# Pixel matmuls of two steps issued one behind the other, a transform unit moved into the fill, and another last reduction, in a fused spectral and 3x3 convolution

## The chip, the cores and the metric

One Trainium2 chip, all 8 NeuronCores. Each core takes one of the 8 images and runs the same program; no core talks to another. The time is that of the slowest core, in microseconds of device time, as the median of several runs.

## The reference, cut to what matters

```python
# x: (8, 256, 256, 64) float32
def _gn(v, G=32, eps=1e-5):                     # group norm over height, width and 2 channels
    g = v.reshape(B_, H_, W_, G, C_ // G)
    m = jnp.mean(g, axis=(1, 2, 4), keepdims=True)
    s = jnp.var(g, axis=(1, 2, 4), keepdims=True)
    return ((g - m) / jnp.sqrt(s + eps)).reshape(v.shape)

def _L0(u):                                     # spectral convolution, 64 x 32 modes kept
    u_ft = jnp.fft.rfft2(u, axes=(1, 2))
    top = einsum('bxyi,ioxy->bxyo', u_ft[:, :32, :32, :], w_pos)
    bot = einsum('bxyi,ioxy->bxyo', u_ft[:, h - 32:, :32, :], w_neg)
    return jnp.fft.irfft2(out_ft, s=(h, w), axes=(1, 2))

x = x + _L0(_gn(x))
x = x + conv3x3(_gn(x))                         # 64 -> 64 channels, stride 1, pad 1
```

## The kernel before

The kernel has three phases on each core. Phase A reads the image and takes its forward transform. Phase M streams 64 blocks of mode weights of 1 MB each from memory and multiplies them with the modes, for 32 values of ky. Phase B takes the inverse transform, adds the image, normalizes and convolves, and writes the result.

**End of phase M.** For each ky, PE writes two PSUM banks; VectorE (DVE) masks them (L723) and sums 8 or 16 groups of 64 columns into the modes `om` (L726). For the last ky, `pick_last` masks and reduces the two banks apart (L736, L739) and adds the two sums (L742). Then PE crosses and turns the last modes (L621, L635), and phase B begins behind a barrier. While PE waits for weights near the end, `keep_running` issues matmuls whose result nobody reads (L582).

**Phase B, fill.** Eight transform units `over_kx(d)` (L953, 16 weight loads and matmuls in the trace for 8 in the program, since float32 runs as two) write `T_BANKS[d]` and the next bank. `take_t(d)` copies them to `th`: units in `T_ACT` wholly on ScalarE (ACT, four copies, L1074), the others half on ACT (two copies) and half on DVE (two copies, L1192). In the first four units every second matmul has a one-column matmul ahead of it (L949, `PAUSE`). `over_ky(h)` (L973, 4 matmuls, 8 in the trace) makes step h, which is 8 rows of pixels, in two PSUM banks; there are 32 steps. DVE adds the image (`add_pixels`, L1202), GpSimd (POOL) forms four combinations of neighbouring columns (`first_parts` in two halves for step 0, then `parts(h)` for h = 1 to 31, three instructions L1283, L1284, L1285), ACT scales them into float16 (`high_first`, `high`, L1083, L1089) and DVE makes the float16 remainder (`low_first`, `low`, L1207, L1212). PE fills its waits there with matmuls that nobody reads (L1018).

**Phase B, blocks.** 33 output blocks. Block k has four `product`s (L1005, 24 matmuls), in the order `ORDER = (1, 0, 2, 3)`; it needs `low(k)`. Between the second and the third product PE makes the pixels of step k + 4, and in blocks 2 and 5 a transform unit too. ACT and DVE per block:

```python
plus_minus(k)                     # ACT, then high(k + 2)
join_sides(k - 1); low(k + 1)     # DVE
join_sums(k); add_pixels(k + LEAD)
```

The order on each engine is that of the code; semaphores join the engines. The pixel steps use one pair of banks (0, 1) from step 4 on, so step h waits until DVE has added step h - 1. `parts(h)` needs `add_pixels(h)`, and `high(h)` needs `parts(h)`. So the last steps are: `parts(31)` on POOL, `high(31)` on ACT, `low(31)` on DVE, block 31 on PE.

Of the kernel before, what the change touches and what calls it, by code (L numbers as in the profile page):

```python
# [522 lines left out]
def phase_m(nc, w_all, cst_in, late_consts_in, ps, cst, con, ident, ones, taps, mean0, dev0, room, late, xc, om, oc, terms, stat, w_in):  # L523
# [23 lines left out]
    with ExitStack() as ctx:  # L547
# [145 lines left out]
        def _(dve):  # L693
# [35 lines left out]
            def pick_last(n):  # L729

                reduced = (om[:, :, :, 0, n], row[:, :].rearrange("p (a o) -> p o a", a=2))
                for k in range(NBK):
                    g = NBK * n + k
                    dve.wait_ge(o_done, g + 1)
                    mask = con("block_mask")[:, KI * k:KI * (k + 1)].unsqueeze(2).broadcast_to([P, KI, C])
                    nc.vector.tensor_tensor(picked[:, n % 2, k, :, :], ps[:, M0 + g % BANKS, :].rearrange("p (i o) -> p i o", i=KI),  # L736
                                            mask, ALU.mult).then_inc(o_evac, 1)
                    dve.wait_ge(o_evac, g + 1)
                    nc.vector.tensor_reduce(reduced[k], picked[:, n % 2, k, :, :].rearrange("p i (a o) -> p o a i", a=2),  # L739
                                            AX.X, ALU.add).then_inc(last_reduced, 1)  # L740
# [586 lines left out]
```

## Time and profile before

| | before |
|---|---|
| time, median of 3 runs | 502.36 us (501.9 to 503.47) |
| the profiled execution: its time | 505.42 us |
| its span, slowest core (core 2) | 503.6 us |
| spans of all cores | 500.2 to 503.6 us |
| phase B of core 2 | begins at 269.3 us |
| PE busy | 409.0 us, 81% of the span |
| DVE busy | 405.7 us, 81% |
| POOL busy | 228.4 us, 45% |
| ACT busy | 177.2 us, 35% |
| mean granted TensorE clock, core 2 | 0.887 |

Times in the trace count from the span's start. Busy shares are means over phases with different limits: POOL's 45% is nearly all from phase B, which takes 47% of the span. An instruction's duration includes time in which it stands at its engine and can't go on.

### The profile page before, as it was taken

Reading aid. Unit: us, or ns where it says so; the run is one execution under the profiler, and the core shown is the slowest. Engines: PE = TensorE matmul, PEld = TensorE weight load, DVE = VectorE, ACT = ScalarE, POOL = GpSimd, SP = SyncE. Lnnn points to the kernel's source line nnn. Section 1 sums busy time; section 2 is a strip of 40 time slices with the busy share of each in tenths; the row PEclk is TensorE's granted clock in tenths of the full one; section 3 lists DMA queues with packets and bytes.
Section 4 is the critical chain, followed back from the end, with each engine's and each line's share of the span. In section 5 each row is a group of like instructions: output and inputs, shape, how many; then the busy total and the mean of one; then the engine's idle time right before and its main releaser. Section 6 shows DMA issues by size and latency. Waiting matters only on the chain. (4 is left out here: it accounts for less than half of the span.)

```text
span 503.6 us, 5977 instructions; the slowest of 8 cores (500.2 to 503.6 us)
## 1 busy us (share of the span) xinstructions
PE 409.0 (81%) x2270; PEld 177.6 (35%) x2270; DVE 405.7 (81%) x500; ACT 177.2 (35%) x195; POOL 228.4 (45%) x110
## 2 busy tenths in 40 slices
PE   1866599476766576668879979999999999999995
PEld 1211164111211121002127835554444454445442
DVE  3576682699999887668666569999999999999995
ACT  0576530300010020002004555865555555555561
POOL 0056500000000000000000699999999999999970
PEclk9999998667777665556999999999999999999999
DMA  8999999999999999999974343455555545552232
GB/s 228 329 333 331 341 316 342 335 331 327 330 342 330 321 334 328 334 329 329 332 239 118 134 168 73 150 165 168 167 169 166 167 159 167 168 167 85 83 117 103
DMA packets 23196, 119.04 MB, mean 236 GB/s; under 512 B 2112, under 2 KB 2368, under 8 KB 10880
## 3 DMA queue, kind: packets, MB, share of 16 engines
q1 hardware_dynamic: 23168, 118.66, 72.5%
q8 instruction: 18, 0.29, 0.2%
q14 instruction: 10, 0.08, 0.1%
HBM read 101.74 MB, written 16.91 MB: 236 GB/s over the span
## 5 line engine op out<-in xcount | busy, mean ns | idle before, releaser
L1283 POOL TENSOR_TENSOR b_vb<-b_yb 128x1024 f32<-128x1024 f32 x31 | 109.9, 3544 | 0.0
L1289 POOL CAST b_wh<-b_wt 128x1024 f16<-128x1024 f32 x1 | 1.0, 1036 | 218.4 <-DVE b_wt L1184 218.4
L1212 DVE SCALAR_TENSOR_TENSOR b_zl<-b_vb,b_sc,b_zh 128x2048 f16<-128x2048 f32 x31 | 83.3, 2686 | 3.1 <-ACT b_zh L1083 3.1
L1005 PE MATMUL ps<-b_zh,b_wh 128*128 128x512 f16 (+2 forms) x288 | 77.1, 356 | 3.9 <-DVE b_zl L1212 1.7
L1005 PE MATMUL ps<-b_zl,b_wh 128*128 128x512 f16 (+2 forms) x288 | 76.8, 355 | 0.0
L1005 PE MATMUL ps<-b_zh,b_wl 128*128 128x512 f16 (+2 forms) x288 | 76.7, 355 | 0.0
L595 PE MATMUL ps<-room,cst 128*32 128x512 f32 x256 | 49.7, 891 | 31.6 <-DVE cst L715 15.2
L1099 ACT ACTIVATE b_pm<-ps,stat,b_sc 128x512 f32<-128x512 f32 (+1 forms) x66 | 47.0, 762 | 78.9 <-DVE b_ob L1233 66.5
L1083 ACT ACTIVATE b_zh<-b_vb,b_sc 128x2048 f16<-128x2048 f32 x31 | 61.9, 1998 | 14.4 <-POOL b_vb L1285 14.4
L723 DVE TENSOR_TENSOR m_picked<-ps,cst 128x512 f32<-128x512 f32 x62 | 41.9, 699 | 29.1 <-PE ps L595 28.2
L595 PE MATMUL ps<-late,cst 128*32 128x512 f32 x256 | 43.0, 773 | 25.0 <-DMA late<-w_all 10.6
L726 DVE TENSOR_REDUCE om<-m_picked 128x64 f32<-128x1024 f32 x31 | 59.9, 1934 | 1.1
L1285 POOL TENSOR_TENSOR b_vb<-b_yb 128x512 f32<-128x512 f32 x31 | 49.8, 1605 | 0.0
L1233 DVE SCALAR_TENSOR_TENSOR b_ob<-ps,b_sc,b_ob 128x1024 f32<-128x1024 f32 (+1 forms) x33 | 41.5, 1258 | 6.8 <-PE ps L1005 5.8
L353 PE MATMUL ps<-room,cst 128*64 128x512 f32 x128 | 33.2, 651 | 14.8 <-DMA room<-x 11.6
L1223 DVE SCALAR_TENSOR_TENSOR b_ob<-ps,b_sc,b_pm 128x1024 f32<-128x1024 f32 (+1 forms) x33 | 41.2, 1249 | 1.8 <-ACT b_pm L1099 1.8
L1202 DVE TENSOR_TENSOR b_yb<-ps,b_xt 128x1024 f32<-128x1024 f32 x32 | 38.6, 1210 | 3.3 <-PE ps L973 1.8
L1284 POOL TENSOR_TENSOR b_vb<-b_yb 128x512 f32<-128x512 f32 x31 | 40.4, 1305 | 0.0
L510 POOL TENSOR_TENSOR late<-late 128x2048 f32<-128x2048 f32 x5 | 22.7, 4542 | 38.9 <-ACT late L397 38.9
L1005 PEld LDWEIGHTS ps<-b_zh,b_wh 128*128 128x128 f16 x288 | 25.8, 98 | 36.5 <-issue 8.3
L1005 PEld LDWEIGHTS ps<-b_zl,b_wh 128*128 128x128 f16 x288 | 28.2, 98 | 28.6
L1005 PEld LDWEIGHTS ps<-b_zh,b_wl 128*128 128x128 f16 x288 | 28.2, 98 | 28.5
(156 smaller groups left out, 418.1 us busy)
## 6 DMA issues: line engine op xcount, KB each, us to landing
room<-w_all SPq DMA_DIRECT2D x32, 1024.0 KB, 12.9
late<-w_all SPq DMA_DIRECT2D x32, 1024.0 KB, 12.9
room<-x SPq DMA_DIRECT2D x16, 1024.0 KB, 19.7
b_xt<-x_b SPq DMA_DIRECT2D x16, 1024.0 KB, 7.2
out<-b_ob SPq DMA_DIRECT2D x32, 512.0 KB, 3.1
cst<-constants SPq DMA_DIRECT2D x1, 552.5 KB, 5.0
cst<-constants SPq DMA_DIRECT2D x1, 357.5 KB, 11.7
kw<-kernels SPq DMA_DIRECT2D x1, 144.0 KB, 5.1
```

Source lines behind the costliest of these rows:

```text
L595: last = nc.tensor.matmul(ps[32 * tq:32 * tq + KB * NCOL, M0 + g % BANKS, :], st[:, n % 2, KB * tq:KB * (tq + 1), :].rearrange("p k n -> p ...
L723: nc.vector.tensor_tensor(picked[:, n % 2, k, :, :], ps[:, M0 + g % BANKS, :].rearrange("p (i o) -> p i o", i=KI), mask, ALU.mult).then_in ...
L726: nc.vector.tensor_reduce(om[:, :, :, 0, n], picked[:, n % 2, :, :, :].rearrange("p k i (a o) -> p o a (k i)", a=2), AX.X, ALU.add).then_i ...
L1005: last = nc.tensor.matmul(ps[:, CV + i, at * PH:(at + len(pairs)) * PH], w[:, part, 2 * side:2 * side + 2, :].rearrange("p q o -> p (q o)" ...
L1083: nc.scalar.activation(z_slot(zh, h), v_slot(h), ACT.Copy, scale=col["rstd"]).then_inc(z_hi, 1)
L1099: last = nc.scalar.activation(pm[:, side, 0:n], ps[:, CV + 1, 0:n], ACT.Identity, scale=scale, bias=mean)
L1212: v.scalar_tensor_tensor(z_slot(zl, h), v_slot(h), col["rstd"], z_slot(zh, h), ALU.mult, ALU.subtract).then_inc(z_lo, 1)
L1223: v.scalar_tensor_tensor(ob[:, k % OB, :, 0:n], ps[:, CV, 0:n].unsqueeze(1).broadcast_to([P, 2, n]), col["inv_f"], pm[:, :, 0:n], ALU.mult ...
L1233: v.scalar_tensor_tensor(both, ps[:, CV + 2:CV + 4, 0:n], col["inv_f"], both, ALU.mult, ALU.add).then_inc(out_joined, 1)
L1283: nc.gpsimd.tensor_tensor(vb[:, h % VB, :, 0:2, :], cols[:, :, :, 0:PH], cols[:, :, :, 1:1 + PH], ALU.subtract)
L1284: nc.gpsimd.tensor_tensor(vb[:, h % VB, :, 2, :], even, odd, ALU.add)
L1285: nc.gpsimd.tensor_tensor(vb[:, h % VB, :, 3, :], even, odd, ALU.subtract).then_inc(v_made, 1)
```

## The change

There are four edits.

1. **Pairs of steps.** Up to step 9 nothing changes. Then steps 10 and 11 are made in block 6, steps 12 and 13 in block 8, and so on to steps 30 and 31 in block 26; odd blocks from 7 on have no pixel matmuls. From step 11 on the odd steps use banks 2 and 3, and a step waits only for the step before the previous one to be added. DVE, ACT and POOL keep their order in the blocks.
2. **Transform units.** Unit 6 moves from block 2 into the fill, behind step 2, and unit 7 from block 5 to block 4. Unit 6 is now shared by ACT and DVE: `take_t(6)` stands between `high_first(0)` and `high_first(1)` on ACT and between `low_first(0)` and `low_first(1)` on DVE. Units 5 and 6 get the four one-column matmuls each.
3. **Unread matmuls.** Step 3 stands ahead of them; there are 8 and not 8 + 10, and they wait for `take_t(6)`. In phase M they read `ones` and not `taps`.
4. **`pick_last`.** The second bank of the last ky is no longer masked and reduced by two instructions, but by 8 instructions on 64 columns each, which add into two sums in turn; one addition joins them.

```diff
-                    if d < NTH and i % PAUSE == 0:
+                    if d not in (4, 7) and i % PAUSE == 0:
-    T_BANKS = (4, 6, 2, 6, 4, 6, 2, 2)
-    T_ACT = (2, 4, 5, 6, 7)
-    T_AT = {2: 6, 5: 7}
+    T_BANKS = (4, 6, 2, 6, 4, 6, 4, 2)
+    T_ACT = (2, 4, 5, 7)
+    T_AT = {4: 7}
+    PAIRED = 10
-        y_bank_of = lambda h: 2 if h in (1, 3) else 0
+        y_bank_of = lambda h: 2 if h in (1, 3) or h > PAIRED and h % 2 else 0
+                if h == PAIRED + 1:
+                    pe.wait_ge(t_act, 2 * NTH)
-                    pe.wait_ge(y_added, h - 1 if h < LEAD else h)
+                    pe.wait_ge(y_added, h - 1 if h < LEAD or h > PAIRED else h)
             over_ky(2)
+            over_kx(6)
+            over_ky(3)
             keep_running(8)
-            over_ky(3)
-            keep_running(10)
-                if k + LEAD < NH:
+                if k + LEAD < PAIRED:
                     over_ky(k + LEAD)
+                elif k + LEAD < NH and k % 2 == 0:
+                    over_ky(k + LEAD)
+                    over_ky(k + LEAD + 1)
 ...
+                for i in range(KI):
+                    dve.wait_ge(last_summed, i + 1 if i else 1)
+                    chain = last_sum[:, i % 2, :]
+                    nc.vector.scalar_tensor_tensor(chain, ps[:, M0 + g % BANKS, C * i:C * i + C], con("block_mask")[:, KI + i:KI + i + 1],
+                                                   chain, ALU.mult, ALU.add).then_inc(last_summed, 1)
```

On PE, in the fill, from step 0 to the first product, the program had these rows (L973 are pixel steps, L953 transform units, L1018 unread matmuls, L1005 products):

```order
L973 MATMUL ps<-cst,b_th 128x256 x4
L953 MATMUL ps<-cst,om 128x128 x8
L973 MATMUL ps<-cst,b_th 128x256 x8
L1018 MATMUL ps<-b_wh 128x512 x8
L973 MATMUL ps<-cst,b_th 128x256 x4
L1018 MATMUL ps<-b_wh 128x512 x10
L1005 MATMUL ps<-b_zh,b_wh 128x512
```

Now, from steps 1 and 2 to the first product, it has these (L986 steps, L964 transform unit, L960 its one-column matmuls, L1029 unread, L1015 products):

```order
L986 MATMUL ps<-cst,b_th 128x256 x8
L960 MATMUL ps<-halves 128x1
L964 MATMUL ps<-cst,om 128x128 x2
L960 MATMUL ps<-halves 128x1
L964 MATMUL ps<-cst,om 128x128 x2
L960 MATMUL ps<-halves 128x1
L964 MATMUL ps<-cst,om 128x128 x2
L960 MATMUL ps<-halves 128x1
L964 MATMUL ps<-cst,om 128x128 x2
L986 MATMUL ps<-cst,b_th 128x256 x4
L1029 MATMUL ps<-b_wh 128x512 x8
L1015 MATMUL ps<-b_zh,b_wh 128x512
```

Unit 6 stands where 8 unread matmuls stood, and 10 more of those behind step 3 are gone.

On DVE, in the same fill, from the copies of unit 3 to the first `low`, the rows were:

```order
L1192 COPY b_th<-ps 64x64x8 x2
L1202 TENSOR_TENSOR b_yb<-ps,b_xt 128x4x256 x2
L1207 SCALAR_TENSOR_TENSOR b_zl<-b_vb,b_sc,b_zh 128x1024 x2
L1202 TENSOR_TENSOR b_yb<-ps,b_xt 128x4x256 x2
L1212 SCALAR_TENSOR_TENSOR b_zl<-b_vb,b_sc,b_zh 128x2048
```

and they are:

```order
L1207 COPY b_th<-ps 64x64x8 x2
L1217 TENSOR_TENSOR b_yb<-ps,b_xt 128x4x256 x2
L1222 SCALAR_TENSOR_TENSOR b_zl<-b_vb,b_sc,b_zh 128x1024
L1207 COPY b_th<-ps 64x64x8 x2
L1222 SCALAR_TENSOR_TENSOR b_zl<-b_vb,b_sc,b_zh 128x1024
L1217 TENSOR_TENSOR b_yb<-ps,b_xt 128x4x256 x2
L1227 SCALAR_TENSOR_TENSOR b_zl<-b_vb,b_sc,b_zh 128x2048
```

Two copies of unit 6 came between the halves of `low_first`.

## Rows read from the trace of the kernel before

**Rows 1.** The page's chain of work that ended last.

```profile
PE 42%; DVE 2%; POOL 1%; ACT 1%; issue 0%; POOLq 0%
```

**Rows 2.** Two stretches: length, busy PE, PEld, DVE, ACT, POOL, clock, DMA share, GB/s.

```profile
290.30:293.80 3.50, 2.34 (x13) 0.90 (x12) 1.79 (x2) 2.92 (x4) 3.50 (x3) 1.00 0.76 300
334.50:474.30 139.80, 139.80 (x766) 68.47 (x764) 134.66 (x88) 74.72 (x70) 139.80 (x67) 1.00 0.49 150
```

**Rows 3.** Timeline, POOL and DVE, blocks 3 and 4: start, duration, engine, line.

```profile
317.54 2.94 DVE L1212 SCALAR_TENSOR_TENSOR b_zl<-b_vb,b_sc,b_zh 128x2048 f16<-128x2048 f32 x1
318.28 3.33 POOL L1285 TENSOR_TENSOR b_vb<-b_yb 128x512 f32<-128x512 f32 x1
...
324.66 1.28 POOL L1285 TENSOR_TENSOR b_vb<-b_yb 128x512 f32<-128x512 f32 x1
325.90 3.94 POOL L1283 TENSOR_TENSOR b_vb<-b_yb 128x1024 f32<-128x1024 f32 x1
```

**Rows 4.** Timeline of the last step, from POOL's last instruction to block 31.

```profile
483.97 3.33 POOL L1285 TENSOR_TENSOR b_vb<-b_yb 128x512 f32<-128x512 f32 x1
487.33 2.00 ACT L1083 ACTIVATE b_zh<-b_vb,b_sc 128x2048 f16<-128x2048 f32 x1 [2.35 <-POOL b_vb L1285]
489.37 2.35 DVE L1212 SCALAR_TENSOR_TENSOR b_zl<-b_vb,b_sc,b_zh 128x2048 f16<-128x2048 f32 x1 [0.63 <-ACT b_zh L1083]
492.40 0.59 PE L1005 MATMUL ps<-b_zh,b_wh 128*128 128x512 f16 x2
```

**Rows 5.** Timeline of PE: unit 5, two steps, and one step alone.

```profile
283.48 2.05 PE L953 MATMUL ps<-cst,om 128*128 128x128 f32 x16
285.47 2.00 PE L973 MATMUL ps<-cst,b_th 64*128 64x256 f32 x16
346.01 1.13 PE L973 MATMUL ps<-cst,b_th 64*128 64x256 f32 x8
```

**Rows 6.** Timeline of PE: two quarters of unit 3, with one-column matmuls between.

```profile
278.00 0.69 PE L953 MATMUL ps<-cst,om 128*128 128x128 f32 x4
...
278.67 0.69 PE L953 MATMUL ps<-cst,om 128*128 128x128 f32 x4
```

**Rows 7.** Timeline: copies of a transform unit on ACT and DVE.

```profile
280.74 1.19 ACT L1074 ACTIVATE b_th<-ps 64x512 f32<-64x512 f32 x2 [0.28 <-PE ps L953]
280.74 1.40 DVE L1192 COPY b_th<-ps 64x512 f32<-64x512 f32 x2 [0.34 <-PE ps L953]
```

**Rows 8.** Timeline of the fill, from the second half of step 0.

```profile
290.83 1.15 ACT L1089 ACTIVATE b_zh<-b_vb,b_sc 128x1024 f16<-128x1024 f32 x1 [2.14 <-POOL b_vb L1273]
292.01 1.72 DVE L1207 SCALAR_TENSOR_TENSOR b_zl<-b_vb,b_sc,b_zh 128x1024 f16<-128x1024 f32 x1 [1.80 <-ACT b_zh L1089]
292.61 2.26 POOL L1284 TENSOR_TENSOR b_vb<-b_yb 128x512 f32<-128x512 f32 x1
293.65 2.34 DVE L1202 TENSOR_TENSOR b_yb<-ps,b_xt 128x1024 f32<-128x1024 f32 x2
293.79 0.55 PE L1005 MATMUL ps<-b_zh,b_wh 128*128 128x512 f16 x2 [1.16 <-DVE b_zl L1207]
296.08 1.89 POOL L1283 TENSOR_TENSOR b_vb<-b_yb 128x1024 f32<-128x1024 f32 x1
298.50 2.85 DVE L1212 SCALAR_TENSOR_TENSOR b_zl<-b_vb,b_sc,b_zh 128x2048 f16<-128x2048 f32 x1 [2.51 <-ACT b_zh L1083]
```

**Rows 9.** Timeline of the last ky in phase M.

```profile
265.17 0.69 DVE L736 TENSOR_TENSOR m_picked<-ps,cst 128x512 f32<-128x512 f32 x1 [0.68 <-PE ps L595]
...
266.96 0.27 DVE L742 TENSOR_TENSOR om<-om,cst 128x64 f32<-128x64 f32 x1
```

**Rows 10.** Timeline: small DVE instructions, free of each other and each waiting for the one before.

```profile
8.68 3.02 DVE L212 COPY raw_taps<-ps 64x64 f32<-64x64 f32 x18 [6.74 <-PE ps L192]
...
143.21 0.27 DVE L765 SCALAR_TENSOR_TENSOR xc<-xc,oc 128x64 f32<-128x64 f32 x1
143.52 0.29 DVE L767 SCALAR_TENSOR_TENSOR xc<-xc,oc 128x64 f32<-128x64 f32 x1
```

More of the change, by code:

```diff
@@ L147, in program @@
             phase_a(nc, x, w_all, ps, con, ident, ones, mean0, dev0, room, late, xt, xc, om, oc, x_in, w_in)
-            phase_m(nc, w_all, cst_in, late_consts_in, ps, cst, con, ident, ones, taps, mean0, dev0, room, late, xc, om, oc, terms, stat, w_in)
+            phase_m(nc, w_all, cst_in, late_consts_in, ps, cst, con, ident, ones, mean0, dev0, room, late, xc, om, oc, terms, stat, w_in)
         phase_b(nc, x_b, out, late_consts_in, ps, con, halves, taps, w_sq, dev0, om, oc, xc, terms, stat)
@@ L520, in turned_modes, with phase_m @@
             for f in range(2) for a in range(2)]
-def phase_m(nc, w_all, cst_in, late_consts_in, ps, cst, con, ident, ones, taps, mean0, dev0, room, late, xc, om, oc, terms, stat, w_in):
+def phase_m(nc, w_all, cst_in, late_consts_in, ps, cst, con, ident, ones, mean0, dev0, room, late, xc, om, oc, terms, stat, w_in):
     TQ = 4
@@ L581, in keep_running @@
                 for _ in range(count):
-                    nc.tensor.matmul(ps[:, IDLE_BANK, :], ones[:, :], taps[:, 0:2, :, :].rearrange("p i q o -> p (i q o)"), start=True, stop=True)
+                    nc.tensor.matmul(ps[:, IDLE_BANK, :], ones[:, :],
+                                     ones[:, :].unsqueeze(1).broadcast_to([P, 4, P]), start=True, stop=True)
             def multiply(n):
@@ L729, in pick_last @@
             def pick_last(n):
[L731 to L740, printed above, removed]
@@ new lines, in pick_last @@
+                dve.wait_ge(o_evac, g + 1)
+                nc.vector.tensor_reduce(last_sum[:, 0, :], picked[:, n % 2, 0, :, :].rearrange("p i o -> p o i"),
+                                        AX.X, ALU.add).then_inc(last_summed, 1)
+                nc.vector.memset(last_sum[:, 1, :], 0.0).then_inc(last_summed, 1)
+                g += 1
+                dve.wait_ge(o_done, g + 1)
+                for i in range(KI):
[3 more added lines that the diff above has]
+                                                   chain, ALU.mult, ALU.add).then_inc(last_summed, 1)
@@ L744, in take_first_modes @@
+                dve.wait_ge(last_summed, KI + 2)
+                both = [last_sum[:, e, :].rearrange("p (a o) -> p o a", a=2) for e in range(2)]
+                nc.vector.tensor_tensor(om[:, :, :, 0, n], both[0], both[1], ALU.add).then_inc(own_ready, 1)
             def take_first_modes(q):
@@ L1249, in _ @@
             low_first(0)
+            take_t(6)
             low_first(1)
```

18 lines of the change are left out of this document (11 added, 7 removed).

## The prediction

> **What bounds the kernel now.** I read the chain that ended last first: it is all PE [rows 1], and from 334.5 to 474.3 us PE is busy for 139.80 of 139.80 us [rows 2]. By that view a microsecond taken from PE in the blocks is a microsecond of the kernel. But the same row has POOL at 139.80 of 139.80 too, and DVE at 134.66. So I asked next what holds POOL, and how far behind PE it is at the end.
>
> POOL's instruction L1285 took 1.28 us when DVE ran no `low` beside it, and 3.33 us when `low(4)` was asked for at 317.54; L1283 took 3.94 us at 325.90, and 1.89 us at 296.08 [rows 3, 8]. The excess is the same each time: 3.33 - 1.28 = 2.05, 3.94 - 1.89 = 2.05. The reader is to see that `low` and POOL exclude each other: `low` waits for the end of POOL's instruction, then POOL's next one stands for 2.05 us. A step costs POOL 1.89 + 1.28 + 1.28 less 0.04 of overlap at each of three starts, 4.33 us, and a `low` beside it 2.05: about 6.38 us. The Trainium skill, page "SBUF — State Buffer", section "SBUF: two separate sides", says so as a rule: a VectorE operation with two SBUF inputs and a GpSimd operation take a shared port pair by turns, each for its whole instruction. The trace agrees, with 2.05 us.
>
> Then the end. POOL's last instruction ends at 483.97 + 3.33 = 487.30; `high(31)` starts at once, and had waited 2.35 us for it; `low(31)` ends at 489.37 + 2.35 = 491.72; block 31 starts on PE at 492.40 [rows 4]. So the chain POOL, ACT, DVE is only 492.40 - 491.72 = 0.68 us behind PE there (0.64 with the 0.04 us of a semaphore). PE and POOL are both full, and the chain view names only the one that came last.
>
> **The change, part by part.**
>
> *What PE loses in the blocks.* Two steps in a row took 2.00 us and one 1.13 [rows 5]: the second costs 0.87. A step alone occupies PE for 1.07 us, plus about 0.1 us ahead of it; a pair so saves about 0.29 us, and 11 pairs 3.2 us. Unit 6 leaves block 2: it holds PE from 283.48 to 285.47 as unit 5 does, 1.99 us [rows 5]. Unit 7 only moves. PE has 5.2 us less to do in the blocks.
>
> *What POOL has to do.* Nothing is taken away: from the start of `parts(2)`, 296.08 [rows 8], 30 steps of 4.33 us, 129.9, and `low(1)` to `low(30)` beside them, 30 x 2.05 = 61.5: 191.4 us, where the rows have 487.30 - 296.08 = 191.2. PE's savings therefore end at the 0.64 us by which it trails POOL's chain. This holds for any order of DVE and POOL in which POOL never stands idle and the same 30 `low`s fall beside it.
>
> *The fill.* Step 0 and all ahead of it are unchanged, so POOL starts at the same time. A quarter of a unit with its one-column matmul takes 278.67 - 278.00 = 0.67 us [rows 6], a unit 2.68 instead of 1.99. So unit 5 ends at 283.48 + 2.68 = 286.16, steps 1 and 2 at 288.1, unit 6 at 290.8. Its copies take 1.19 us on ACT and 1.40 on DVE [rows 7]: until 292.1 and 292.3. The second `high_first` starts at 292.1 and not at 290.83, and ends at 293.25; `low_first` is asked for at 293.3 and not at 292.01 [rows 8]. POOL's L1284 began at 292.61 and has 1.28 us of its own, so before, `low_first` got its turn at 292.61; now it gets it at 293.86, 1.25 us later, and ends near 294.95. PE's first product starts at about 295.0 instead of 293.79. Behind it `plus_minus(0)`, `high(1)` and `low(1)` move by the same 1.2 us: `low(1)` is asked for at 299.7 instead of 298.50, and takes its turn behind the third instruction of `parts(2)`. DVE then runs a `low` every 6.38 us in step with POOL, and PE's blocks follow it, with short waits where PE has less to do.
>
> Is POOL held? `parts(2)` needs `add_pixels(2)`, which took 1.17 us (2.34 for two) [rows 8]: 294.87 + 1.2 = 296.1, where POOL is free at 296.08. With the way of a semaphore I take 0.12 us late; the bounds are 0 and 0.3.
>
> *The end of phase B.* `low(31)` then ends at 491.72 + 0.12 = 491.84, block 31 starts at 491.9 instead of 492.40: 0.5 us earlier. Bounds: 0.64 if POOL is not held; and a loss of 0.5 if `low(30)` falls behind POOL's last instruction, since PE would then start block 30 late. For the last ones DVE has no pixels to add, so `low(30)` is asked for early enough, as before.
>
> *The waits on PE.* Step 11 waits for unit 7's copies, two blocks earlier. A paired step waits for the step two before it, added at least a block earlier. The weight of the pair falls on the third product of its block and so on `join_sides`, which DVE reaches 2.4 us after `low`; PE ends an even block at most 0.9 us late. These I cost at nothing; without that cover each pair would delay DVE by up to 0.9 us. The fewer unread matmuls cost nothing unless the clock answers (below).
>
> *`pick_last`.* Before, 265.17 to 267.23, 2.06 us [rows 9]. Now eight instructions on 64 columns from PSUM, and one addition of 0.27. No row has this form. From below: 18 copies on 64 columns from PSUM took 3.02 us, 0.167 each [rows 10]. From above: each waiting for the one before, 143.52 - 143.21 = 0.31 us [rows 10]. Here each waits for the one before the last, which allows 0.155. I take 0.167: 7 x 0.167 + 0.27 + 0.04 + 0.27 = 1.75 us, 0.3 less. At 0.31 it would be 2.75, 0.7 us more; if the copies' pace falls by a third, 0.7 less. The Trainium skill speaks against this edit: page "VectorE: DVE Perf Modes", section "Rules for kernel authors", asks for few operations, as each pays its own drain, whether chained or not. By the row it is a gain of 0.3, by that rule, with no start ahead of the end of the one before (8 x 0.27 + 0.31 = 2.47), a loss of 0.4. What unread matmuls read (`ones` or `taps`) changes neither their number nor their size; PE waits for weights there, so it costs nothing.
>
> *Sum.* -0.3 (phase M) - 0.5 (phase B) = -0.8 us: a time of 505.42 - 0.8 = 504.6 for the profiled execution. That execution is 3.06 us above the median of the runs, 502.36, so I give the time against the median: 501.6 us, -0.16%. No change is to be told from the measurement within 0.3%, 1.5 us.
>
> **The rivals.**
>
> *PE is the bound throughout* (faster). Then 3.2 + 2.0 us come off, the fill gives back 1.2, phase M adds 0.3: -4.3, 498.1 us. For it: the chain view and PE's full row. Against: POOL is full in the same row, and its chain trails by 0.64 us. It decides if a `low` need not hold POOL in the new phase. Chance 12%.
>
> *The fill holds POOL* (slower). If unit 6's copies come 0.6 us later than worked out, `low_first` is asked for behind 293.86 and gets the turn after next, 1.24 us later; `add_pixels(2)` then ends at 297.3 and POOL stands idle for 1.4 us, which nothing later gives back. Block 31 starts at 491.72 + 1.4 = 493.1, 0.7 late; less 0.3, the time is 502.8. The same sign has a `low(30)` behind POOL's end: 502.6. For it: the margin is thin. Chance 12%, and 3% of it above 1.5 us, if more than one turn is lost.
>
> *The clock falls* (slower). PE gets gaps of some tenths of a us in the blocks, and 8 unread matmuls instead of 18. A block of 5.3 us of products at the lower of the two levels costs 5.3 us more, of which POOL's chain hides none near the end: 506. Against: a gap of 1.16 us in the fill left the granted clock at 1.00 [rows 2, 8]. Chance 5%.
>
> *`pick_last` costs time* (no change). If each of the eight starts only when the one before has ended, at the 0.27 to 0.31 us of [rows 10], phase M loses 0.4 to 0.7 us and phase B gives back 0.5: 502.3 to 502.6 us. This is what the drain rule of "VectorE: DVE Perf Modes" in the Trainium skill would make of it. Chance 12%, and the rest, 59%, is the forecast.
>
> **How the numbers follow.** The forecast's own range takes the bounds of its terms: -0.64 - 0.7 gives 501.0, and +0.5 + 0.7 gives 503.6, a corner that I cut to 503.2. The rival at 498.1 has more than one part in ten, so the lower end reaches towards it, to 500.0, and leaves most of it out; the upper end leaves the clock out: 500.0 to 503.3. Faster by over 0.3%: the first rival, 0.12, and a little of the forecast's lower end, 0.14. Slower: 0.08. Same: 0.78.
>
> **What would show it.** Right: POOL without idle time from 287 us to about 487.4, `low` still 2.4 to 3.4 us; `high(31)` waiting for POOL; PE with idle time before blocks (waiting for L1227, the new line of `low`), some 2 to 4 us in all; first product at +1.2 us from the start of phase B; eight small instructions within 1.5 us. Wrong: POOL idle before `parts(2)`; fewer than 30 long POOL instructions; or `high(31)` waiting for DVE or PE and block 31 starting over a microsecond earlier.

## The result and the profile after

The changed kernel took 504.85 us (median of 11 runs, 504.12 to 507.99), the kernel before 503.01 us on the same chip (11 runs, 501.9 to 503.87). The ratio is 1.0049, 95% interval 1.0034 to 1.0063: slower by about 2.5 us (1.8 us between the two medians), where 501.6 us and no measurable change were forecast. (The ratios here and below are formed from executions in which neither die was disturbed, and are not the quotients of the medians, which would be 1.0037 here.)

| | before | after |
|---|---|---|
| the profiled execution: its time | 505.42 us | 504.37 us |
| its span, slowest core | 503.6 us (core 2) | 502.6 us (core 4) |
| phase B begins, all cores | 265.8 to 269.3 us | 262.5 to 265.1 us |
| start of phase B to `low(31)`, core 0 | 220.14 us | 222.70 us |
| the same, over the eight cores | 220.06 to 220.14 us | 222.67 to 225.32 us |

The two profiled executions reach phase B at different times, by 3 us and more, and this alone hides the loss: the profiled time of after is the smaller one. The phases ahead of it hold almost the same program, and they take this or that long from one execution to the next. So everything below is counted inside phase B, from the first matmul of its first transform unit, on one core at a time. Counted so, before repeats itself to 0.1 us over eight cores, and after has lost 2.6 us on the best core and 5.2 on the worst.

The page of after, its chain that ended last (before it was all PE [rows 1]):

```profile
PE 31%; DVE 12%; issue 2%; ACT 2%; DVEq 0%
```

The blocks of after on core 4 in one window (start:end and length, then busy time and instructions of PE, weight loads, DVE, ACT and POOL, the granted clock, DMA share, GB/s), which answers to the second row of [rows 2]:

```profile
340.00:480.00 140.00, 138.11 (x761) 68.75 (x760) 138.66 (x87) 73.37 (x66) 138.15 (x66) 0.99 0.46 146
```

The reader is to see that no engine is full any more. PE and POOL, which were both busy for 139.80 of 139.80 us, stand idle for 1.9 us each on this core, the one that lost most. None of them alone bounds the blocks now; what does is a loop that passes through several, as the next rows show.

**The turn that is lost.** Timeline of DVE on core 0 of after, blocks 5 to 7 (start, duration, engine, line, operation; in brackets the idle time before it and what ended it; L1227 is `low`, L1238 `join_sums`, L1217 `add_pixels`, L1248 `join_sides`). A turn is the place that a `low` gets between two instructions of POOL:

```profile
333.01 2.93 DVE L1227 SCALAR_TENSOR_TENSOR b_zl<-b_vb,b_sc,b_zh 128x2048 f16<-128x2048 f32 x1
...
337.06 1.21 DVE L1217 TENSOR_TENSOR b_yb<-ps,b_xt 128x1024 f32<-128x1024 f32 x1
338.90 1.28 DVE L1248 SCALAR_TENSOR_TENSOR b_ob<-ps,b_sc,b_ob 128x1024 f32<-128x1024 f32 x1 [0.64 <-PE ps L1015]
340.11 4.06 DVE L1227 SCALAR_TENSOR_TENSOR b_zl<-b_vb,b_sc,b_zh 128x2048 f16<-128x2048 f32 x1
```

And POOL beside it (L1299, L1300 and L1301 are the three instructions of `parts`):

```profile
333.75 3.94 POOL L1299 TENSOR_TENSOR b_vb<-b_yb 128x1024 f32<-128x1024 f32 x1
...
338.89 1.28 POOL L1301 TENSOR_TENSOR b_vb<-b_yb 128x512 f32<-128x512 f32 x1
340.12 1.90 POOL L1299 TENSOR_TENSOR b_vb<-b_yb 128x1024 f32<-128x1024 f32 x1
341.97 3.33 POOL L1300 TENSOR_TENSOR b_vb<-b_yb 128x512 f32<-128x512 f32 x1
```

Up to block 5, `low` is asked for 0.74 us ahead of L1299 (333.01 against 333.75), runs first, and L1299 stands behind it, 3.94 us. Block 6 holds the first pair, two blocks behind unit 7. PE ends it late, `join_sides` waits 0.64 us, and `low` comes at 340.11, where L1299 comes at 340.12. L1299 wins (1.90 us, its own time); `low` waits for its end and takes 4.06 us; now it is L1300 that stands, 3.33 us. From here to `low(29)` it has this place. On all eight cores a `low` ends up there. The steps from one `low` to the next on this core are 6.38 us up to the pair, then 7.10 and 7.50, then twenty of 6.44 or 6.45.

A lost turn is not yet a loss. The kernel before had one too: in [rows 3] `low(4)` is asked for at 317.54, ahead of L1285, while `low(5)` comes at 324.66 together with L1285, which takes its own 1.28 us, and from then on it is L1283 that stands, 3.94 us. POOL stayed full all the same. What counts is the new place: behind L1299 it costs time, in two ways.

The first is in the steps that follow. POOL and DVE of core 0 further on:

```profile
469.04 1.90 POOL L1299 TENSOR_TENSOR b_vb<-b_yb 128x1024 f32<-128x1024 f32 x1
470.89 3.32 POOL L1300 TENSOR_TENSOR b_vb<-b_yb 128x512 f32<-128x512 f32 x1
474.18 1.27 POOL L1301 TENSOR_TENSOR b_vb<-b_yb 128x512 f32<-128x512 f32 x1
475.49 1.90 POOL L1299 TENSOR_TENSOR b_vb<-b_yb 128x1024 f32<-128x1024 f32 x1
```

```profile
470.08 3.00 DVE L1227 SCALAR_TENSOR_TENSOR b_zl<-b_vb,b_sc,b_zh 128x2048 f16<-128x2048 f32 x1
...
474.20 1.21 DVE L1217 TENSOR_TENSOR b_yb<-ps,b_xt 128x1024 f32<-128x1024 f32 x1
```

L1301 ends at 474.18 + 1.27 = 475.45, and the next L1299 starts at 475.49, 0.08 us behind the end of `add_pixels` (474.20 + 1.21 = 475.41), which makes what it reads. Where POOL waits for nothing, its next instruction starts 0.04 to 0.05 us ahead of the recorded end of the one before (470.89 against 469.04 + 1.90 = 470.94); here it starts 0.04 us behind it. So each step is a closed loop: L1299, `low` behind it, `join_sums`, `add_pixels`, L1299. 475.49 - 469.04 = 6.45 us, against 6.375 where POOL sets the pace. Such a gap is easy to overlook; it comes twenty times.

The second is at the end. POOL's last instruction, and DVE from `low(30)` to `low(31)`, on core 0 of after:

```profile
480.63 1.28 POOL L1301 TENSOR_TENSOR b_vb<-b_yb 128x512 f32<-128x512 f32 x1
```

```profile
482.03 2.34 DVE L1227 SCALAR_TENSOR_TENSOR b_zl<-b_vb,b_sc,b_zh 128x2048 f16<-128x2048 f32 x1
484.29 1.28 DVE L1238 SCALAR_TENSOR_TENSOR b_ob<-ps,b_sc,b_pm 128x1024 f32<-128x1024 f32 x1
485.67 1.28 DVE L1248 SCALAR_TENSOR_TENSOR b_ob<-ps,b_sc,b_ob 128x1024 f32<-128x1024 f32 x1
486.87 2.34 DVE L1227 SCALAR_TENSOR_TENSOR b_zl<-b_vb,b_sc,b_zh 128x2048 f16<-128x2048 f32 x1
```

POOL is done at 480.63 + 1.28 = 481.91, and `low(30)` starts 0.12 us behind that. So `parts(31)` has no `low` beside it (its L1301 takes 1.28 us, before 3.33), 29 long POOL instructions are left of 30, and POOL saves 2.05 us. But DVE still has `low(30)`, `join_sums` and `join_sides` to do ahead of `low(31)`, which starts 4.96 us behind POOL's end; before, it was 2.07, and DVE even waited for `high(31)` [rows 4]. The same 0.12 and 4.96 us (to 0.01) stand on all eight cores of after. At the end DVE sets the time, not POOL.

The sum for core 0, against the 220.37 us that the same core needs without pairs (the first experiment), from one `low` to the next: at the lost turn 7.10 + 7.50 - 2 x 6.375 = 1.85 us, one L1299; twenty steps by 0.07, 1.4; and at the end 0.9 come back, since the last two steps take 5.51 + 4.84 instead of 5.42 + 5.85. Together 2.33 = 222.70 - 220.37. So the place of `low` as such costs 1.85 - 0.9, 0.9 us, and POOL's waits for pixels 1.4.

**What came as worked out.** The fill on core 4, which answers to [rows 8] (ACT and DVE copy unit 6; L1222 is `low_first`, L1015 the first product):

```profile
284.91 1.40 DVE L1207 COPY b_th<-ps 64x512 f32<-64x512 f32 x2 [1.06 <-PE ps L964]
287.31 1.29 DVE L1222 SCALAR_TENSOR_TENSOR b_zl<-b_vb,b_sc,b_zh 128x1024 f16<-128x1024 f32 x1 [1.00 <-ACT b_zh L1103]
288.66 0.55 PE L1015 MATMUL ps<-b_zh,b_wh 128*128 128x512 f16 x2 [0.36 <-DVE b_zl L1222]
289.94 1.89 POOL L1299 TENSOR_TENSOR b_vb<-b_yb 128x1024 f32<-128x1024 f32 x1 [0.20 <-DVE b_yb L1217]
```

From the start of phase B (262.94) to the first product it is 25.72 us, before 293.79 - 269.30 = 24.49: 1.23 later, 1.2 forecast. POOL was held 0.20 us ahead of `parts(2)`, 0.12 forecast. And `pick_last`, which answers to [rows 9]:

```profile
258.89 1.63 DVE L748 SCALAR_TENSOR_TENSOR m_last_sum<-ps,cst,m_last_sum 128x64 f32<-128x64 f32 x8 [0.60 <-PE ps L597]
260.56 0.27 DVE L752 TENSOR_TENSOR om<-m_last_sum 128x64 f32<-128x64 f32 x1
```

From the last bank to the end 1.94 us instead of 2.06: eight instructions at 0.20 us each, where 0.167 was taken.

**The clock.** Cores 0, 1 and 7 lost their turn in block 6, core 6 in block 5, cores 2, 3 and 5 in block 4, and core 4 lost one in block 3 and others behind it. On core 2 two windows show what came before it:

```profile
296.00:298.00 2.00, 1.93 (x8) 0.87 (x9) 2.00 (x3) 0.29 (x1) 2.00 (x2) 0.82 0.00 0
298.00:300.00 2.00, 2.00 (x6) 0.50 (x4) 2.00 (x3) 1.16 (x2) 2.00 (x2) 0.50 0.00 0
```

The granted clock is 0.50 there, the lower level (1.2 GHz), and PE had just stood for 1.95 us ahead of block 1, waiting for `low(1)`:

```profile
296.07 0.61 PE L1015 MATMUL ps<-b_zh,b_wh 128*128 128x512 f16 x2 [1.95 <-DVE b_zl L1227]
```

Before, with ten more unread matmuls in the fill, the clock was 1.00 on all eight cores in windows of 10 us from 290 to 340 us. In after it fell to 0.83 to 0.86 between 290 and 300 us on cores 2, 3 and 4, three of the five that lost their turn early. Cores 0 and 1 stayed at 1.00 to 340 us and lost it all the same. Cores 4 to 7 were at 0.81 to 0.83 from 326 to 330 us, and cores 4 and 5 at 0.81 for some microseconds from 312 and from 340 us too. So cores 5 and 6, which lost their turn early, never were at 0.50 there, only at 0.81.

### The profile page after: what moved, and what is told of

It reads as the page before. It is cut to its first block and busy times, and to the rows that moved or that the text cites. A ratio compares the mean times of both kernels' runs of the same rounds, so it can differ in the third digit from the quotient of the medians.

```text
span 502.6 us, 5997 instructions; the slowest of 8 cores (499.7 to 502.6 us)
## 1 busy us (share of the span) xinstructions
PE 401.7 (80%) x2276; PEld 178.2 (35%) x2276; DVE 413.7 (82%) x509; ACT 176.1 (35%) x193; POOL 227.4 (45%) x110
## 5 line engine op out<-in xcount | busy, mean ns | idle before, releaser
L1227 DVE SCALAR_TENSOR_TENSOR b_zl<-b_vb,b_sc,b_zh 128x2048 f16<-128x2048 f32 x31 | 92.3, 2978 | 2.4 <-ACT b_zh L1097 2.4
L1300 POOL TENSOR_TENSOR b_vb<-b_yb 128x512 f32<-128x512 f32 x31 | 86.7, 2797 | 0.0
L1015 PE MATMUL ps<-b_zh,b_wh 128*128 128x512 f16 (+2 forms) x288 | 78.6, 362 | 5.4 <-DVE b_zl L1227 3.1
L1015 PE MATMUL ps<-b_zl,b_wh 128*128 128x512 f16 (+2 forms) x288 | 78.6, 362 | 0.0
L1015 PE MATMUL ps<-b_zh,b_wl 128*128 128x512 f16 (+2 forms) x288 | 78.1, 361 | 0.0
L597 PE MATMUL ps<-room,cst 128*32 128x512 f32 x256 | 42.4, 770 | 35.8 <-DVE cst L717 22.5
L1299 POOL TENSOR_TENSOR b_vb<-b_yb 128x1024 f32<-128x1024 f32 x31 | 66.9, 2158 | 3.3 <-DVE b_yb L1217 2.7
L597 PE MATMUL ps<-late,cst 128*32 128x512 f32 x256 | 40.1, 728 | 27.5 <-DVE cst L717 13.5
L1248 DVE SCALAR_TENSOR_TENSOR b_ob<-ps,b_sc,b_ob 128x1024 f32<-128x1024 f32 (+1 forms) x33 | 41.2, 1248 | 4.7 <-PE ps L1015 4.3
L1301 POOL TENSOR_TENSOR b_vb<-b_yb 128x512 f32<-128x512 f32 x31 | 44.7, 1443 | 0.0
L1238 DVE SCALAR_TENSOR_TENSOR b_ob<-ps,b_sc,b_pm 128x1024 f32<-128x1024 f32 (+1 forms) x33 | 41.2, 1248 | 1.2 <-ACT b_pm L1113 1.2
L1217 DVE TENSOR_TENSOR b_yb<-ps,b_xt 128x1024 f32<-128x1024 f32 x32 | 38.6, 1209 | 4.2 <-PE ps L986 2.7
L1015 PEld LDWEIGHTS ps<-b_zh,b_wh 128*128 128x128 f16 x288 | 25.5, 99 | 41.8 <-issue 7.9
L1015 PEld LDWEIGHTS ps<-b_zh,b_wl 128*128 128x128 f16 x288 | 28.6, 99 | 29.7 <-issue 3.7
L1015 PEld LDWEIGHTS ps<-b_zl,b_wh 128*128 128x128 f16 x288 | 28.6, 99 | 29.6 <-issue 3.2
```

The lines of the kernel that those rows point to most:

```text
L597: last = nc.tensor.matmul(ps[32 * tq:32 * tq + KB * NCOL, M0 + g % BANKS, :], st[:, n % 2, KB * tq:KB * (tq + 1), :].rearrange("p k n -> p ...
L1015: last = nc.tensor.matmul(ps[:, CV + i, at * PH:(at + len(pairs)) * PH], w[:, part, 2 * side:2 * side + 2, :].rearrange("p q o -> p (q o)" ...
L1227: v.scalar_tensor_tensor(z_slot(zl, h), v_slot(h), col["rstd"], z_slot(zh, h), ALU.mult, ALU.subtract).then_inc(z_lo, 1)
L1238: v.scalar_tensor_tensor(ob[:, k % OB, :, 0:n], ps[:, CV, 0:n].unsqueeze(1).broadcast_to([P, 2, n]), col["inv_f"], pm[:, :, 0:n], ALU.mult ...
L1248: v.scalar_tensor_tensor(both, ps[:, CV + 2:CV + 4, 0:n], col["inv_f"], both, ALU.mult, ALU.add).then_inc(out_joined, 1)
L1299: nc.gpsimd.tensor_tensor(vb[:, h % VB, :, 0:2, :], cols[:, :, :, 0:PH], cols[:, :, :, 1:1 + PH], ALU.subtract)
```

## The experiments

Theory: a limit in lateness. Unit 7 and the pair make PE end a block so late that `low` comes behind L1299 at POOL; one turn is lost, and after it POOL waits for pixels. Rivals: the fill (later first product, unit 6), the clock, `pick_last`, or pairs as such. The kernel before, on the same chips, took 500.83 us (median of 23 runs) beside runs 1 to 4 and 499.63 us (of 31) beside runs 5 to 8. Times given as "to `low(31)`" are from the start of phase B on one core.

**1. No pairs.**

```diff
-    PAIRED = 10
+    PAIRED = 32
```

> The changed kernel with its steps one at a time in one pair of banks, as before; the seventh unit in the fill, unit 7 in block 4, the new pick_last and the unread matmuls stay. My theory (a block that ends late costs low its turn at POOL, and from then on POOL waits for pixels at 6.445 us a step instead of 6.375): without the pair, the cores whose clock stays at 1.00 have no DVE wait of over 0.6 us before join_sides in block 6, keep 6.375 us a step to the end, and their phase B falls from 222.7 to about 220 us; the slowest core is near the kernel before, ratio 0.998 to 1.002, if no core loses its turn in block 4 through the clock, and up to 1.004 if one does. Rival 1, the fill is what costs: phase B stays at 222.7 us on all cores, ratio 1.005. Rival 2, fewer unread matmuls and the clock cost it: cores with a granted clock below 1.00 after block 0 stay at 222.7 or above, the others fall.

Measured: 503.01 us, ratio 1.0041 (1.0025 to 1.0057). In the profile seven cores have 220.35 to 220.39 us to `low(31)`, no wait ahead of `join_sides`, steps of 6.37 and 6.38 throughout. Core 5 lost its turn in block 4 (a wait of 1.42 us) behind a granted clock of 0.83 between 300 and 310 us; it took 222.77 us and was the slowest by 4.2 us of span. So the fill as such costs 0.25 us up to `low(31)` (220.37 against 220.1). In this execution one core of eight, behind a fall of its clock, made the whole program late. The phase B expected for the seven cores came; the ratio is above the 1.002 expected if no core loses a turn, and just above the 1.004 if one does. All six executions of this run (502.6 us and more) are above the highest of the kernel before (502.35): without any pair the program is still late. That it is so in the other five for the same reason is likely, but they have no trace.

**2. Pairs from block 10.**

```diff
-    PAIRED = 10
+    PAIRED = 14
```

> The changed kernel with pairs from block 10 on (steps 14 and 15 the first) instead of block 6. My theory: what is late in block 6 is unit 7 (2.0 us, two blocks before) and the pair (0.87 us) together, and core 0 missed its turn there by about 0.1 us (low asked for at 340.11, a POOL instruction ended at 340.12). PE regains some 0.05 us a block, so a first pair four blocks later is 0.2 us less late: cores with a steady clock keep their turn and fall to about 220 us for phase B; cores that lost it in block 4 stay at 222.7. Rival, any pair delays DVE wherever it is: all cores still change to 6.445 us a step, only four blocks later, and phase B gains 4 x 0.07 = 0.3 us at most. Rival, the fill: no change, ratio 1.005.

Measured: 502.76 us, ratio 1.0031 (1.0019 to 1.0043). Six cores kept their turn, with waits of 0.56 to 0.58 us at the first pair, and have 220.42 to 220.45 us. Cores 4 and 7, whose clock fell at 290 to 310 us, lost it in block 4 (1.41 and 1.38 us) and have 222.81 and 222.83. A pair does not cost a turn wherever it stands, and the fill alone, where the clock holds, costs none. From block 6 to block 10 PE regained 0.06 us (0.63 to 0.57), not the 0.2 of the expectation; it was enough all the same.

**3. Pixels ahead of `join_sums`.**

```diff
-                join_sums(k)
                 if k + LEAD < NH:
                     add_pixels(k + LEAD)
+                join_sums(k)
```

> The changed kernel with add_pixels ahead of join_sums in each block on DVE. My theory: after the lost turn, POOL's next parts waits for add_pixels, which stands behind low and join_sums (1.85 + 3.00 + 1.2 + 1.2 less overlaps, a loop of 6.445 us). With add_pixels ahead of join_sums that loop is 1.2 us shorter, POOL never waits for pixels, and each step takes 6.375 us even after a lost turn: 24 steps x 0.07 = 1.7 us of the 2.6 come back, phase B 220.5 to 221 us, ratio 1.001 to 1.002. Rival, something other than the pixels sets 6.445 (low's own 3.00 us, or PE): the step stays at 6.44. Risk: join_sums 1.2 us later can hold PE's second product by up to 1.1 us where PE is not behind, which would cost at most 1.1 us once.

Measured: 504.51 us, ratio 1.0072 (1.0046 to 1.0097), worse, not better. The trace says both why the mechanism was right and why the edit is bad. All cores lost a turn, in block 4 already, but behind it six of them step by 6.38 us. Core 0, POOL and then DVE:

```profile
406.48 1.28 POOL L1301 TENSOR_TENSOR b_vb<-b_yb 128x512 f32<-128x512 f32 x1
407.71 1.90 POOL L1299 TENSOR_TENSOR b_vb<-b_yb 128x1024 f32<-128x1024 f32 x1
```

```profile
402.62 2.76 DVE L1227 SCALAR_TENSOR_TENSOR b_zl<-b_vb,b_sc,b_zh 128x2048 f16<-128x2048 f32 x1
405.31 1.21 DVE L1217 TENSOR_TENSOR b_yb<-ps,b_xt 128x1024 f32<-128x1024 f32 x1
```

The pixels are there at 406.52, 1.19 us ahead of L1299, and the gap before L1299 is gone: the loop through `add_pixels` is what made 6.445 of 6.375. These six cores have 221.24 to 221.31 us to `low(31)`, above the 220.5 to 221 expected. Since POOL waits for nothing here, the 0.9 us that they have above the 220.37 of run 1 are the other part of the loss by itself: `low(30)` starts 0.12 us behind POOL's end here too, and `low(31)` 4.96. The price is on PE, which waits for `join_sums` in block 1:

```profile
297.49 0.60 PE L1015 MATMUL ps<-b_zh,b_wh 128*128 128x512 f16 x2 [0.86 <-DVE b_ob L1238]
```

With that on top of unit 7, `join_sides` waits 0.85 us in block 4 and the turn is gone without any pair. Cores 1 and 4, two of three whose clock fell too, lost a second turn (`low` beside L1301), step by 6.49 us and have 224.9 us. The expected ratio of 1.001 to 1.002 missed. The two cores that set the time had both the fall of the clock and this wait on PE, the risk named there and counted as harmless; what each of the two did is not separated.

**4. More unread matmuls.**

```diff
-            def keep_running(count):
+            def keep_running(count, ready=(t_act, 6)):
...
+                if k == 1:
+                    keep_running(7, (pm_made, 1))
```

> The changed kernel with seven more unread matmuls (about 1.5 us) in the 1.95 us in which PE waits for low(1) ahead of block 1. If the clock's fall on cores 2 and 3 at 297 us (0.50 for 3.4 us, behind that wait) comes of the wait, the granted clock stays 1.00 on all cores there, and these cores lose their turn at block 6 like core 0, not at block 4. My theory: all eight cores then have phase B at 222.6 to 222.8 us, cores 4 and 5 too (225.3 and 224.1 before), ratio 1.001 to 1.004. Rival, the clock is the whole cause: phase B falls to 220 us on all cores. Rival, the clock falls whatever PE does: nothing changes, ratio 1.005.

Measured: 503.80 us (502.92 to 504.01), ratio 1.0054 (1.0039 to 1.0069). The seven matmuls fill the wait:

```profile
295.29 1.67 PE L1029 MATMUL ps<-b_wh 128*128 128x512 f16 x7
297.39 0.60 PE L1015 MATMUL ps<-b_zh,b_wh 128*128 128x512 f16 x2 [0.43 <-DVE b_zl L1229]
```

The granted clock is 1.00 on all eight cores from 290 to 340 us. And all eight lose their turn in the same place, block 6, with waits of 0.62 to 0.64 us, and take 222.68 to 222.72 us. This is the cleanest evidence that the loss needs no fall of the clock: without any, the changed kernel still has 2.6 us more than before on every core. The ratio is above the range given for it; 2.6 us of 500.8 are 1.0052, and the range had been drawn too low for what the text beside it said.

**5. Pairs alone, in the kernel before.**

```diff
+    PAIRED = 10
-        y_bank_of = lambda h: 2 if h in (1, 3) else 0
+        y_bank_of = lambda h: 2 if h in (1, 3) or h > PAIRED and h % 2 else 0
...
+                elif k + LEAD < NH and k % 2 == 0:
+                    over_ky(k + LEAD)
+                    over_ky(k + LEAD + 1)
```

> The kernel before with the pairs alone (from block 6, second pair of banks); units 6 and 7 stay in blocks 2 and 5, the fill and pick_last as before. Before, DVE waits 0.33 to 0.40 us for PE ahead of join_sides from block 6 on. A wait of 0.57 us kept low's turn at POOL in the run with pairs from block 10, one of 0.62 lost it. My theory: the pair adds 0.87 us on top of that wait, over the limit, so all cores lose the turn at the first pair or the next, then run at 6.445 us a step: phase B from 220.1 to about 222.5 us, ratio 1.004 to 1.006. Rival, the pairs take time from PE and nothing is lost: phase B 219.5 to 220 us, ratio 0.998 to 1.0. Rival, the loss needs the later first product or the unit in the fill: ratio 1.0.

Measured: 501.57 us, ratio 1.0042 (1.0028 to 1.0057). DVE of core 0 in before, and then in this run, at the end of the same block:

```profile
342.44 1.28 DVE L1233 SCALAR_TENSOR_TENSOR b_ob<-ps,b_sc,b_ob 128x1024 f32<-128x1024 f32 x1 [0.35 <-PE ps L1005]
```

```profile
338.53 1.28 DVE L1239 SCALAR_TENSOR_TENSOR b_ob<-ps,b_sc,b_ob 128x1024 f32<-128x1024 f32 x1 [1.22 <-PE ps L1008]
339.73 3.47 DVE L1218 SCALAR_TENSOR_TENSOR b_zl<-b_vb,b_sc,b_zh 128x2048 f16<-128x2048 f32 x1
```

0.35 + 0.87 = 1.22: the pair's weight falls on the wait in full. All eight cores lose the turn there and take 222.42 to 222.46 us. The pairs alone are enough here, where fill, unread matmuls and `pick_last` are those of before, and the clock is 1.00 from 290 to 340 us on all cores.

**6. `pick_last` alone**, in the kernel before (the function as in the change).

> The kernel before with the new pick_last alone. By the traces its chain takes 1.94 us instead of 2.06: 0.1 us less, and phase B as before, 220.1 us. Ratio 0.999 to 1.001, whatever the theory. Rival: the new pick_last changes how the clock or the cores stand at the start of phase B, so that turns are lost: ratio 1.003 or more.

Measured: 499.43 us, ratio 1.0000 (0.9988 to 1.0013). Phase B takes 220.05 to 220.15 us, as before, and its eight instructions take 1.63 us as in after. No share in the loss, and no gain that can be measured.

**7 and 8. Both cures, and no pairs with a steady clock.** Run 4 with

```diff
-    PAIRED = 10
+    PAIRED = 14
```

> The changed kernel with both changes that kept turns: seven unread matmuls ahead of block 1 and pairs from block 10 on. My theory: the unread matmuls keep the clock at 1.00 on all cores in blocks 1 to 5, and the first pair comes 0.06 us inside the limit (DVE waits 0.57 us there, 0.62 loses): phase B 220.4 us on all eight cores, 0.3 us above before as far as low(31), but 0.3 less at PE's last product, and the ratio 0.998 to 1.001. Rival, the clock falls on some core all the same: ratio 1.003.

and with `PAIRED = 32`:

> The changed kernel without pairs and with seven unread matmuls ahead of block 1. My theory: no core loses its turn (without pairs seven of eight kept it, and the eighth lost it behind a fall of the clock), phase B 220.4 us on all cores to low(31), PE's last product 0.3 us earlier than before, ratio 0.998 to 1.0. Set beside the run with late pairs it says what pairs give where no turn is lost: by the theory nothing, since POOL's step of 6.375 us sets the pace. Rival, PE is the bound: the run with late pairs is faster than this one by 0.1 us for each of its 9 pairs.

Measured: 499.24 us, ratio 0.9996 (0.9979 to 1.0013), and 499.13 us, ratio 0.9993 (0.9981 to 1.0005). No core loses a turn in either: 220.42 to 220.46 and 220.31 to 220.47 us. The pair of block 10 on core 0 of the first, which shows a late `low` that still has its turn:

```profile
361.37 1.28 DVE L1250 SCALAR_TENSOR_TENSOR b_ob<-ps,b_sc,b_ob 128x1024 f32<-128x1024 f32 x1 [0.56 <-PE ps L1015]
362.56 2.34 DVE L1229 SCALAR_TENSOR_TENSOR b_zl<-b_vb,b_sc,b_zh 128x2048 f16<-128x2048 f32 x1
```

It even takes only 2.34 us instead of 2.93. What pairs give where no turn is lost can be read by setting the two side by side, core 0, 340 to 470 us, first with pairs and then without:

```profile
340.00:470.00 130.00, 129.39 (x725) 65.48 (x723) 129.26 (x83) 69.53 (x62) 130.00 (x63) 1.00 0.42 146
```

```profile
340.00:470.00 130.00, 130.00 (x717) 64.07 (x716) 130.00 (x83) 66.78 (x61) 130.00 (x62) 1.00 0.41 146
```

PE gets idle time, POOL stays full, and the end does not move: nothing, as POOL sets the pace. Neither version is to be told from the kernel before; no run beat it. Beside run 1, which lacks only the seven unread matmuls and has 1.0041, run 8 also says what the falls of the clock cost, each run taken against before on its own chip: about 0.5% of the whole, with no pair in the program.

**9. The limit, closer.** Run 4 with `PAIRED = 12`, the first pair in block 8; one execution, 503.40 us beside 501.10 of before.

> The changed kernel with seven unread matmuls ahead of block 1 and the first pair in block 8 (steps 12 and 13) instead of 6 or 10. DVE's wait ahead of join_sides at the first pair was 0.63 us in block 6 (turn lost) and 0.57 us in block 10 (turn kept). My theory, a fixed limit between these two and PE regaining about 0.015 us a block: a wait of 0.60 us in block 8, and the turn falls one way on all eight cores alike or splits them, as the limit is within some hundredths of a us; phase B is 220.4 us on a core that keeps the turn and 222.6 on one that loses it, with nothing between. Rival, a loss that grows with lateness: values between the two.

All cores wait 0.61 or 0.62 us. Cores 0 and 4 lose the turn (222.57 and 222.55 us), the other six keep it (220.48 to 220.52). `low` and what POOL did beside it, core 0:

```profile
352.15 1.28 DVE L1250 SCALAR_TENSOR_TENSOR b_ob<-ps,b_sc,b_ob 128x1024 f32<-128x1024 f32 x1 [0.61 <-PE ps L1015]
353.35 4.09 DVE L1229 SCALAR_TENSOR_TENSOR b_zl<-b_vb,b_sc,b_zh 128x2048 f16<-128x2048 f32 x1
...
353.40 1.88 POOL L1301 TENSOR_TENSOR b_vb<-b_yb 128x1024 f32<-128x1024 f32 x1
```

and core 1:

```profile
352.00 1.28 DVE L1250 SCALAR_TENSOR_TENSOR b_ob<-ps,b_sc,b_ob 128x1024 f32<-128x1024 f32 x1 [0.61 <-PE ps L1015]
353.20 2.34 DVE L1229 SCALAR_TENSOR_TENSOR b_zl<-b_vb,b_sc,b_zh 128x2048 f16<-128x2048 f32 x1
...
353.24 4.05 POOL L1301 TENSOR_TENSOR b_vb<-b_yb 128x1024 f32<-128x1024 f32 x1
```

In both, `low` is recorded 0.04 or 0.05 us ahead of POOL's instruction. Once POOL has it, once DVE, and 2 us hang on it. No core is in between: a loss with a step, not with a slope.

**10. Half of unit 7.** Run 4, with four of unit 7's eight pairs of matmuls left out, so that half of its values are not computed; one execution, 500.04 us beside 501.10.

```diff
-                for i in range(CT):
+                for i in range(CT) if d != 7 else (0, 1, 2, 3):
```

> The changed kernel with seven unread matmuls ahead of block 1, pairs from block 6, and half of unit 7 left out (four of its eight pairs of matmuls; half of that unit's values are not computed), so that PE has 1.0 us less to do in block 4. My theory, unit 7 and the pair together put PE over the limit: without 1.0 us of the unit the wait of 0.63 us in block 6 is gone, no core loses its turn, phase B is 220.4 us on all cores. Rival, the pair alone costs the turn: 222.7 us as with the whole unit.

No wait ahead of `join_sides` on any core, no turn lost, 220.39 to 220.46 us, with the pairs from block 6 as in the change. So it is unit 7 and the pair together; neither alone reaches the limit from where PE stands after the new fill (run 1 has the unit alone, this one the pair with half of it).

## Why the prediction was wrong

**What bounds the kernel** was right: POOL with `low` beside it, not PE. Where no turn is lost, what PE saves ends as read: POOL stays full in runs 7 and 8, and the end of phase B does not follow PE, as the rival with PE as the bound (498.1 us) wanted.

**The exclusion of POOL and `low`** was right too, 2.05 us (3.94 against 1.90, 3.33 against 1.28), and so was the rule of the Trainium skill behind it. But I drew from it only what it costs, not who gets it. The Trainium skill, page "SBUF — State Buffer", section "SBUF: two separate sides", also says that whichever of the two starts first has the port pair for its whole instruction; by that, a `low` asked for a moment late waits for all of L1299. The trace agrees, with 4.06 us at 340.11, and in run 9 the two sides of one moment.

**The fill** was right: first product 1.23 us later (1.2), POOL held 0.20 us (0.12, bounds 0 and 0.3).

**`pick_last`** was right in sign and mis-sized: 0.12 us less instead of 0.3, as the eight instructions took 0.20 us each and not 0.167. By the drain rule of the Trainium skill (page "VectorE: DVE Perf Modes", section "Rules for kernel authors") the sum was a loss of 0.4 us; the trace does not agree with that here, as those of after and of run 6 have a gain of 0.1. The time of run 6 cannot tell either.

**The step that failed** is "The waits on PE", where the prediction says "These I cost at nothing; without that cover each pair would delay DVE by up to 0.9 us". The cover was taken from the order of DVE's work: `join_sides` is reached 2.4 us after `low`. In the trace of before DVE already waited there:

```profile
336.09 1.29 DVE L1233 SCALAR_TENSOR_TENSOR b_ob<-ps,b_sc,b_ob 128x1024 f32<-128x1024 f32 x1 [0.37 <-PE ps L1005]
337.29 2.48 DVE L1212 SCALAR_TENSOR_TENSOR b_zl<-b_vb,b_sc,b_zh 128x2048 f16<-128x2048 f32 x1
...
337.58 3.94 POOL L1283 TENSOR_TENSOR b_vb<-b_yb 128x1024 f32<-128x1024 f32 x1
```

It waited 0.3 to 0.4 us in each of the blocks 5 to 10 of this core, and `low` came 0.29 us ahead of POOL's instruction, with no more than that to spare for a pair of 0.87. And it was priced as a delay, 0.9 us, where it is a threshold: at the first pair a wait of up to 0.58 us cost no turn, 0.61 and 0.62 us went either way, above that every turn was lost, and the next `low`s stood 1.85 us later at once. Of the loss in time 2.3 us were left at `low(31)`.

**With it fell** "any order of DVE and POOL in which POOL never stands idle and the same 30 `low`s fall beside it". Neither condition held. In the new place POOL waits for the pixels, 0.07 us a step. `parts(h)` waits for `add_pixels(h)`, which has a number four blocks ahead on DVE; but POOL runs three steps ahead of `low`, so it asks for these pixels just when DVE adds them. I had checked this wait in the fill only. And only 29 `low`s fell beside POOL, the sign of being wrong that the prediction had named. It had this case as a bound, "a loss of 0.5 if `low(30)` falls behind POOL's last instruction", and in a rival, but left it out of the sum because "`low(30)` is asked for early enough, as before". On all eight cores of after it came 0.12 us behind POOL's end, and that cost 0.9 us net, as the six cores of run 3 show.

**The clock** as a rival was put at 5%. It fell on some cores, and not where I had looked for it: in the wait ahead of block 1 (1.95 us). The 2.5 us do not need it, since all cores lose 2.6 without it (run 4). But it is a second way to the same loss, enough alone: core 5 of run 1 and cores 4 and 7 of run 2 lost a turn with no pair near, and these runs stay at 1.0041 and 1.0031. So the changed kernel has two causes for one loss, and to take away only one of them does not bring the time back; runs 7 and 8 took away both. On cores 4 and 5 of after, which were below 1.00 four and three times, more than one turn was lost: 225.32 and 224.10 us. The rival had also priced it as slower products (506 us), where it costs by the lost turn. The evidence for unread matmuls as the cure is the count: in the profiles with the new fill and without the seven, 9 of 32 cores had a granted clock of 0.50 for 3.4 us, beginning within 1.4 us of the end of that wait (three in after; one, two and three in runs 1 to 3), in each of the four executions at least one; with the seven, none of 40 in five executions; with the old fill, none of 24 in three. Cores 5, 6 and 7 of after, at 0.81 only from 312 or 326 us on, do not count here.

**The phase B gain** of 0.5 us, where no turn is lost, measured 0.2 to 0.3: PE's last product of run 7 stands 229.88 us behind the start of phase B, of run 8 229.90, of run 1 229.80, before 230.11. POOL held 0.2 instead of 0.12 is part of it. With 0.1 us of `pick_last` that is 0.3 to 0.4 us, seen in the traces alone: the ratios of 0.9996 and 0.9993 agree with it, but with no gain as well.

Left open: what held the clock of cores 4 to 7 at 0.81 in the blocks of after, and whether the change has a part in it. No other profile here has it in the blocks of phase B, but ahead of phase B every one has it on some cores, before too (0.81 on core 0 from 74 to 90 us). The Trainium skill, page "TensorE: Matmul & The Clock Gate", Part 1, describes a peak-current limit at 13/16 of the full clock that takes a whole die and is held while the load lasts. The trace agrees in the level, 0.81, but not in the rest: in the blocks it took cores 4 and 5 three times and cores 6 and 7 only once, and ended each time within 7 us, with PE busy for 4.00 of 4.00 us before and after. Also open is whether `low` can be brought back to its first place once the turn is lost: no run tries it.

## What to carry to other kernels

Where two engines exclude each other by whole instructions, find out how long before its turn the later one asks, and treat that as a budget: lateness inside it is free, lateness beyond it sets the later one back by a whole instruction and moves both engines into another rhythm. That by itself may cost nothing, as in the kernel before at 324.66 us; the waits of the new rhythm, and what is left to do when the other engine has ended, must be worked out afresh. Evening out work in pairs saves time on average and worsens the worst block; ask for the peak lateness (here unit 7 and the pair, two blocks apart), not for the sum. And read the small waits of the engine behind: 0.3 us a block ahead of `join_sides` in the profile before said that little was left to give. Last, when one cure leaves the time as it was, ask for a second cause before giving the first one up: runs 1 and 2 cured the pairs and showed it on six or seven cores of eight, and the slowest core hid it.

## What the runs showed of the hardware

The race for the port pair is decided within hundredths of a microsecond: at 0.61 or 0.62 us of wait six cores of run 9 kept the turn and two lost it. With the clock at 1.00 and the same turns kept, the eight cores of one program agree in a stretch of 220 us to 0.1 us (0.16 in run 8), so that a single profile tells 0.3 us apart in it, where the whole time of one execution does not tell 2. PE's wait of 1.95 us ahead of block 1 was followed by a granted clock of 0.50 on 9 of 32 cores and left it at 1.00 on others in the same execution; the wait of 1.73 us at the same place before, with ten more unread matmuls in the fill, left it at 1.00 on all 24. With seven unread matmuls in that wait it stayed at 1.00 on 40 of 40 cores.
